# A two-layer attention and mixture kernel: the 96 contraction rows of keys and queries ordered by place in the head, then part

## The chip, the cores and the metric

The kernel runs on one core of one Trainium2 chip. The metric is device time in microseconds of one launch; several executions are timed and their median is given. A profile of one further execution, taken by the hardware profiler, has a time of its own.

## The reference, cut to what matters

The input `x` (4 batches x 256 tokens x 256 features) passes through four gated residual layers: a product with the context in FP8 rounding, a mixture of experts with small per-head matrices, a causal attention of 16 heads of 16 features whose keys and values are both the context, and a block-sparse feed-forward layer.

```python
x = x + tanh(g_xattn[0]) * L0_xattn(layernorm(x), ctx, mask)
x = x + tanh(g_ffn[0])   * L0_ffn(layernorm(x), ...)
x = x + tanh(g_xattn[1]) * L1_xattn(layernorm(x), ctx, ctx)
x = x + tanh(g_ffn[1])   * L1_ffn(layernorm(x), Wr, br, W1, W2)
```

The change is in the third layer. There, with `q` the normed tokens and `k` the context, both split into 16 heads of 16 features, the scores are

```python
scores = jnp.einsum('bhqd,bhkd->bhqk', q, kj) * SCALE
scores = jnp.where(causal[None, None], -jnp.inf, scores)
```

followed by a softmax and the product with the values.

## The kernel before, in words

**Scores from bf16 parts.** A score is a sum over only 16 features, and it is wanted in nearly float32 precision. The kernel splits every query and key value into three bf16 parts: high, middle (high part of the rest) and low (the rest of the rest). The products that count are six: high by high, high by middle, high by low, middle by high, middle by middle, low by high. They are laid along TensorE's contraction rows: 6 groups x 16 features = 96 rows (`KQ`). Before the change row `16 * k + d` holds feature `d` of group `k`. Three more rows (`KQ` to `KS`) carry the row maximum.

**Keys.** The context is reordered by ScalarE's `key_order` (L530: it reads contiguously and writes each head's features 8 float32 apart), transposed by TensorE, and cast to the three parts in `kpart` (L536, ScalarE). Once a part is there, SyncE's queue issues the key transfers (L351): each copies one part, 512 KB, from the 128 partitions of `kpart` to 16 partitions of `kst`, one group. Six transfers fill the 96 rows for all heads and batches. They are counted in `key_in`, for which TensorE waits once, before the first `row_scores`. Behind them on the same queue stands the load of W1 (L353), which ScalarE's cast to `W1_h` (L637) needs, after four `expert_gelu` calls in its program order.

**Queries.** For each batch `b` the six groups are made in `qparts` (tokens on partitions; per token and head 96 bf16 values), seen through the view `qpart` with dimensions (token tile, head, group, feature):

- `query_high` (ScalarE, L614): the high part, cast from `xn`, written to groups 0 to 2; 1536 elements per partition. For batch 0 this is done in pieces, `first_parts`, at L646 and L649.
- `query_rest` (GpSimd, L454; L465 for batch 0): the query minus its high part, which it reads from `qpart`.
- `query_middle` (VectorE for batch 1, L873 and L874, and for batch 0 in `first_middle`, L878 and L879; ScalarE for batches 2 and 3, L620): groups 3 and 4.
- `query_low` (GpSimd, L459; L469 for batch 0): the rest minus the middle part, read from `qpart`, written to group 5.
- `query_transposes` (TensorE, L1244): per head, 96 columns of `qparts` become 96 rows in PSUM; `query_copy` (ScalarE, L630) copies them to `qst`.

**Order.** After the mixture layer (`mix`, L1217) TensorE makes idle turns (L1139, matmuls of no use to the result), then batch 0's transposes. The rest runs in slots, an order written out by hand on every engine: `row_scores` (L1278, L1281) and VectorE's maximum (L916) for batch `s` in slot `s`; `scores` (L1302, L1303), the exponential (L679), GpSimd's triangle (L392) and `values` (L1316) one slot later; the feed-forward layer after that. Slot 0 has VectorE's `query_middle(1)` after its tenth row unit. Slot 1 has ScalarE's `query_high(3)` between two exponentials, and at its end `query_middle(3)` and the four copies of batch 3. The row maxima go to `qst` by three small DMAs (L365).

Of the kernel before, what the change touches and what calls it, by code (L numbers as in the profile page):

```python
# [30 lines left out]
TB = S // P  # L31
C = D // P
H, HD = 16, 16
# [10 lines left out]
KQ = 6 * HD  # L44
# [15 lines left out]
def gated_blocks(nc, x, ctx, mask, g_xattn, g_ffn, swT, sb, w1r, b1r, w2r, b2r, w3T, b3, wrT, br, W1T, W2T, out):  # L60
# [4 lines left out]
    def row(v):  # L65
        return v.rearrange("(a n) -> a n", a=1)

    with ExitStack() as es:
        def sbuf(name, shape, dt=F32):
            return es.enter_context(nc.sbuf_tensor(name, shape, dt))  # L70

        def sem(name):
            return es.enter_context(nc.semaphore(name))
# [6 lines left out]
        ident_b = sbuf("ident_b", [P, P], BF16)  # L80
# [67 lines left out]
        b2x = sbuf("b2x", [P, B])  # L148

        qparts = sbuf("qparts", [P, 2 * TB * H * KQ], BF16)  # L150
        qpart = qparts[:].rearrange("p (a t h k d) -> p a t h k d", a=2, t=TB, h=H, k=6)
        ones_rows = qparts[0:3 * 32, 0:C * S]
        prob = sbuf("prob", [P, NPROB, S + P])
        kpart = prob[:].rearrange("p a s -> p (a s)").bitcast(BF16).rearrange("p (k c s) -> p k c s", k=3, c=C)
        kst = sbuf("kst", [P, H, B * S], BF16)
# [75 lines left out]
        neg_made, key_in, ones_in = sem("neg_made"), sem("key_in"), sem("ones_in")  # L231
# [15 lines left out]
        def tiles(a, b):  # L247
            return a[:, TB * b:TB * (b + 1), :]
# [13 lines left out]
        def halves(b):  # L262

            return b + 2
# [17 lines left out]
        def query_bank(b, i):  # L282

            return (1, 5, 7, 3)[i] if b == 0 else 5 + i % 2
# [44 lines left out]
        @block.sync  # L329
        def _(sp):  # L330
            for b in range(2):
                sp.dma_start(tiles(x0, b), tiles(x_v, b)).then_inc(in_x[b], 16)
            for b in range(2):
                sp.dma_start(tiles(cx, b), tiles(ctx_v, b)).then_inc(in_ctx[b], 16)
            for b in range(B):
                sp.wait_ge(in_ctx[b], 16)
            sp.dma_start(mask_row, mask.rearrange("b o d -> o b d")).then_inc(in_mask, 16)
            sp.dma_start(swT_s[:], swT).then_inc(in_sw, 16)
            for a, v in ((w1_s[:, 0:HD], w1r), (w1_s[:, HD:HD + 1], b1r), (w2_s[:, 0:HD], w2r), (w2_s[:, HD:HD + 1], b2r)):
                sp.dma_start(a, v).then_inc(in_w12, 16)  # L340
            sp.dma_start(w3_s[:], w3T).then_inc(in_w3, 16)
            sp.dma_start(b3_s[:], row(b3).broadcast_to((P, D))).then_inc(in_b3, 16)
            sp.dma_start(sb_s[:], row(sb).broadcast_to((P, E0))).then_inc(in_sb, 16)
            sp.dma_start(br_s[:], row(br).broadcast_to((P, E1))).then_inc(in_br, 16)
            sp.dma_start(wr_s[:], wrT).then_inc(in_wr, 16)
            sp.wait_ge(rows_one, 1)
            sp.dma_start(kst[KQ:KS, :, :], ones_rows).then_inc(ones_in, 16)
            for part, groups in enumerate(((0, 3, 5), (1, 4), (2,))):
                sp.wait_ge((kh_done, km_done, kl_done)[part], 2)
                for k in groups:  # L350
                    sp.dma_start(kst[HD * k:HD * (k + 1), :, :], kpart[:, part, :, :]).then_inc(key_in, 16)  # L351
            sp.wait_ge(x1_done, B)
            sp.dma_start(raw_w, W1T.rearrange("p c n -> p (c n)")).then_inc(in_W1, 16)  # L353

            sp.wait_ge(W1_high, 1)
            sp.wait_ge(W1_low, C)
            sp.dma_start(raw_w, W2T.rearrange("p m n -> p (m n)")).then_inc(in_W2, 16)

            def neg_max_rows(b):

                sp.wait_ge(negT_done, b + 1)
                if b >= 3:
                    sp.wait_ge(score_ps, H * (b - 2))
                for n in range(3):
                    sp.dma_start(qst[b % 3][KQ + n:KQ + n + 1, :, :], negT[H * n:H * (n + 1), :]).then_inc(neg_rows[b], 16)  # L365

            def store(b):
                for t in range(TB * b, TB * (b + 1)):
                    sp.wait_ge(res_done, t + 1)
                    sp.dma_start(out_v[:, t, :], res[:, t, :]).then_inc(out_done, 16)  # L370

            for s in range(SLOTS):
                if s < B:
                    neg_max_rows(s)
                if s >= 3:
                    store(s - 3)
            store(B - 1)
            sp.wait_ge(out_done, 16 * T)
# [672 lines left out]
        def _(pe):  # L1051
# [175 lines left out]
            def query_transposes(b, i):  # L1227
                t, half = divmod(i, 2)
                pe.wait_ge(qpart_done, halves(b) if b else t + 1)
                if b == 0:  # L1230
                    pe.wait_ge(qm2_done, t + 1)
                    pe.wait_ge(qh2_done, t + 1)

                if b == 0 and i == 3:
                    pe.wait_ge(z_done, B)
                elif b == 1 and i < 2:
                    pe.wait_ge(qst_done, 4)
                elif b >= 1 and i >= 2:
                    pe.wait_ge(qst_done, 4 * b + i - 1)
                elif b >= 2:  # L1240
                    pe.wait_ge(negT_done, b - 1)
                    pe.wait_ge(qst_done, 4 * b)
                for h in range(8):
                    last = nc.tensor.transpose(PSB[0:KQ, query_bank(b, i), P * h:P * (h + 1)],  # L1244
                                               qpart[:, b % 2, t, 8 * half + h, :, :].rearrange("p k d -> p (k d)"), ident_b[:])
                last.then_inc(qT_ps, 1)

            down(0)
# [7 lines left out]
            pe.wait_ge(x2_done, 2)  # L1256
            idle_turns(6, 6)
            query_transposes(0, 0)
            query_transposes(0, 1)
            idle_turns(2, 6)  # L1260
            query_transposes(0, 2)
            query_transposes(0, 3)

# [228 lines left out]
```

## Time and profile before

| | |
|---|---|
| median of 3 runs | 220.37 us (219.25 to 222.29) |
| the profiled execution's own time | 221.88 us |
| its span, first to last instruction | 220.1 us |
| PE busy | 178.2 us (81%) |
| DVE busy | 139.6 us (63%) |
| ACT busy | 119.2 us (54%) |
| POOL busy | 99.2 us (45%) |
| mean granted TensorE clock | 0.946 |

PE is TensorE, DVE VectorE, ACT ScalarE, POOL GpSimd, SP SyncE. Busy time sums an engine's instructions; a matmul's end is modelled. The span leaves 221.88 - 220.1 = 1.8 us of the execution outside it. Times in the rows below count from the span's start. L351 is line 351 of the kernel before.

### The profile page before, as it was taken

Reading aid. Unit: us, or ns where it says so; the run is one execution under the profiler, and the core shown is the slowest. Engines: PE = TensorE matmul, PEld = TensorE weight load, DVE = VectorE, ACT = ScalarE, POOL = GpSimd, SP = SyncE. Lnnn points to the kernel's source line nnn. Section 1 sums busy time; section 2 is a strip of 40 time slices with the busy share of each in tenths; the row PEclk is TensorE's granted clock in tenths of the full one; section 3 lists DMA queues with packets and bytes.
Section 4 is the critical chain, followed back from the end, with each engine's and each line's share of the span. In section 5 each row is a group of like instructions: output and inputs, shape, how many; then the busy total and the mean of one; then the engine's idle time right before and its main releaser. Section 6 shows DMA issues by size and latency. Waiting matters only on the chain.

```text
span 220.1 us, 4746 instructions
## 1 busy us (share of the span) xinstructions
PE 178.2 (81%) x1773; PEld 135.9 (62%) x1773; DVE 139.6 (63%) x403; ACT 119.2 (54%) x206; POOL 99.2 (45%) x169
## 2 busy tenths in 40 slices
PE   0069749986899867789668889889996999979994
PEld 0046527663567526555455648778795787968893
DVE  4979595706569797787184985758466243755322
ACT  2696765453765966996684442573636635430220
POOL 7651011300687546495835323663447442650451
PEclk9999965699999996999996999999999699999999
DMA  6786999994000310000000000000100000000001
GB/s 197 218 346 147 112 113 112 111 133 142 4 3 1 132 63 0 5 3 2 5 0 0 3 5 3 1 0 4 31 24 0 3 24 6 20 0 27 25 0 48
DMA packets 6490, 11.42 MB, mean 52 GB/s; under 512 B 1700, under 2 KB 5188, under 8 KB 6085
## 3 DMA queue, kind: packets, MB, share of 16 engines
q1 hardware_dynamic: 5317, 10.08, 22.7%
q10 hardware_dynamic: 1088, 1.05, 1.4%
q8 instruction: 14, 0.23, 0.5%
q14 instruction: 7, 0.06, 0.1%
q0 software_dynamic: 64, 0.00, 0.1%
HBM read 6.74 MB, written 1.05 MB: 35 GB/s over the span
## 4 chain that ended last, share of the span: by engine, by line
PE 53%; DVE 20%; ACT 12%; issue 6%; POOL 4%; DMA 3%; SPq 1%; POOLq 0%; DVEq 0%; ACTq 0%
PE PS L1384 7%; PE PS L1316 5%; PE PS L1377 5%; PE PS L1302 4%; PE PS L1217 3%; DVE negm L916 3%; PE PS L1139 3%; PE PS L1080 3%; PE PS L1350 3%; DVE g_h L1008 2%; PE PS L1057 2%; PE PS L1278 2%; ACT swT_s L630 2%; ACT xn L523 2%; PE PS L1281 2%
## 5 line engine op out<-in xcount | busy, mean ns | idle before, releaser
L679 ACT ACTIVATE prob<-PS 128x384 f32<-128x384 f32 x64 | 28.1, 490 | 21.6 <-PE PS L1303 20.8
L916 DVE TENSOR_REDUCE negm<-PS 128x2 f32<-128x512 f32 (+1 forms) x48 | 31.8, 686 | 10.7 <-PE PS L1281 9.9
L506 POOL TENSOR_TENSOR g_l<-cx,g_h 128x256 fp32r<-128x256 f32 x32 | 23.5, 743 | 32.8 <-DVE g_h L1008 32.8
L392 POOL TENSOR_SCALAR_AFFINE_SELECT prob<-prob 128x256 f32<-128x256 f32 x64 | 24.9, 407 | 24.1 <-ACT prob L679 23.9
L694 ACT ACTIVATE cx<-PS 128x256 f32<-128x256 f32 x32 | 12.3, 384 | 37.2 <-PE PS L1377 26.2
L420 POOL TENSOR_TENSOR rstd<-vare,half_neg 128x2 f32<-128x2 f32 x16 | 11.1, 696 | 26.6 <-DVE vare L717 26.6
L1384 PE MATMUL PS<-W_h,g_h 128*128 128x256 f32 x64 | 20.3, 316 | 2.6 <-ACT cx L694 2.3
L1008 DVE CAST g_h<-cx 128x256 fp32r<-128x256 f32 x32 | 11.0, 350 | 14.7 <-ACT cx L694 14.4
L1278 PE MATMUL PS<-caus_b,ident_b 128*128 128x256 bf16 (+1 forms) x48 | 15.1, 314 | 4.9 <-DVE negm L916 3.8
L1384 PE MATMUL PS<-W_l,g_h 128*128 128x256 f32 x64 | 18.2, 284 | 0.0
L1384 PE MATMUL PS<-W_h,g_l 128*128 128x256 f32 x64 | 18.1, 283 | 0.0
L1377 PE MATMUL PS<-wT_h,W_h 128*128 128x256 f32 x64 | 17.9, 280 | 0.0
L1377 PE MATMUL PS<-wT_h,W_l 128*128 128x256 f32 x64 | 17.9, 280 | 0.0
L1377 PE MATMUL PS<-wT_l,W_h 128*128 128x256 f32 x64 | 17.9, 279 | 0.0
L630 ACT COPY swT_s<-PS 96x1024 bf16<-96x1024 bf16 x12 | 11.4, 1010 | 8.5 <-PE PS L1244 8.5
L1302 PE MATMUL PS<-swT_s,kst 99*128 99x256 bf16 x48 | 12.1, 282 | 4.6 <-ACT prob L679 3.8
L523 ACT ACTIVATE xn<-x,shift,rstd 128x256 f32<-128x256 f32 x20 | 10.9, 594 | 7.9 <-POOL shift L421 7.8
L1384 PEld LDWEIGHTS PS<-W_h,g_h 128*128 128x128 f32 x64 | 12.3, 192 | 4.6 <-ACT cx L694 3.0
L1316 PE MATMUL PS<-prob,vaug 128*32 128x256 f32 (+1 forms) x256 | 14.4, 344 | 0.6 <-DVE hT L937 0.6
L1057 PE MATMUL PS<-ident,kperm 128*128 128x128 f32 x16 | 4.2, 429 | 12.3 <-ACT kperm L530 12.3
L937 DVE COPY hT<-PS 128x256 f32<-128x256 f32 x16 | 6.7, 421 | 11.3 <-PE PS L1316 11.3
L1281 PE MATMUL PS<-kst,swT_s 96*128 96x128 bf16 (+1 forms) x96 | 13.7, 245 | 0.0
(205 smaller groups left out, 486.3 us busy)
## 6 DMA issues: line engine op xcount, KB each, us to landing
kst<-prob SPq DMA_DIRECT2D x6, 512.0 KB, 17.1
swT_s<-in_swT SPq DMA_DIRECT2D x1, 2048.0 KB, 7.9
x<-in_W1T SPq DMA_DIRECT2D x1, 1024.0 KB, 13.0
x<-in_W2T SPq DMA_DIRECT2D x1, 1024.0 KB, 4.9
out<-x SPq DMA_DIRECT2D x8, 128.0 KB, 1.8
x<-in_x ACTq DMA_DIRECT2D x2, 256.0 KB, 4.4
x<-in_x SPq DMA_DIRECT2D x2, 256.0 KB, 4.0
cx<-in_ctx SPq DMA_DIRECT2D x2, 256.0 KB, 6.2
```

The lines of the kernel that those rows point to most:

```text
L392: return nc.gpsimd.affine_select(out=ap, in_=ap, pattern=pattern, base=base, channel_multiplier=mul, compare_op=op, fill=fill)
L506: nc.gpsimd.tensor_tensor(g_l[:, m, :], gT[:, n % 2, :], g_h[:, m, :].bitcast(F32), ALU.subtract).then_inc(g_low, 1)
L630: nc.scalar.copy(qst[b % 3][0:KQ, 8 * half:8 * half + 8, P * t:P * (t + 1)], PSB[0:KQ, query_bank(b, i), :].rearrange("k (h s) -> k h s", ...
L679: nc.scalar.activation(prob[:, u % NPROB, :], PS[:, 3 + u % 2, 0:S + P], ACT.Exp, scale=ATT_SCALE).then_inc(exp_done, 1)
L916: nc.vector.tensor_reduce(to, PS[:, n % 2, :].rearrange("p (h k) -> p h k", k=keys), AX.X, ALU.max, negate=True).then_inc(max_done, 1)
L1008: nc.vector.tensor_copy(g_h[:, n % M1, :], gT[:, n % 2, :]).then_inc(g_high, 1)
L1278: nc.tensor.matmul(v[:, :, keys - P:keys], ident_b[:], caus_b[:].unsqueeze(1).broadcast_to((P, nh, P)), start=True, stop=False, skip_group ...
L1281: last = nc.tensor.matmul(v[:, j, :], qst[b % 3][0:KQ, h0 + j, P * t:P * (t + 1)], kst[0:KQ, key_at(h0 + j), S * b:S * b + keys], start=Fa ...
L1302: nc.tensor.matmul(bank[:, 0:S], kst[0:KS, key_at(h), S * b:S * b + P], qst[b % 3][0:KS, h, :], start=True, stop=True)
L1316: last = nc.tensor.matmul(PS[32 * j:32 * (j + 1), 2, P * kt:S], vaug[:, TB * b + kt, h, :], pr, start=(kt == 0), stop=(kt == TB - 1), skip ...
L1377: last = nc.tensor.matmul(to, l[:, c, P * m:P * (m + 1)], r[:, c, :], start=False, stop=(k == 3 * C))
L1384: last = nc.tensor.matmul(PS[:, result_bank(t), 0:D], l[:, m, tok], r[:, m, :], start=(m == 0 and n == 0), stop=(m == M1 - 1 and n == 2))
```

## The change

The contraction rows are reordered: row `6 * d + k` now holds feature `d` of group `k`, for keys and queries alike. The sums are over the same 96 products. Three places follow:

- the view `qpart` has its last two dimensions exchanged in memory, so that the 16 features of one group, one head, lie 6 bf16 values (12 bytes) apart where they lay side by side; every instruction that reads or writes `qpart` has this step. A second view, `qrows`, names the 96 values of a head in memory order.
- a key transfer writes partitions `k`, `k + 6`, ..., `k + 90` in place of 16 partitions in a row.
- the query transposes read `qrows`, 96 contiguous values as before.

```diff
         qparts = sbuf("qparts", [P, 2 * TB * H * KQ], BF16)
-        qpart = qparts[:].rearrange("p (a t h k d) -> p a t h k d", a=2, t=TB, h=H, k=6)
+        qrows = qparts[:].rearrange("p (a t h r) -> p a t h r", a=2, t=TB, h=H)
+        qpart = qparts[:].rearrange("p (a t h d k) -> p a t h k d", a=2, t=TB, h=H, d=HD)
...
                 for k in groups:
-                    sp.dma_start(kst[HD * k:HD * (k + 1), :, :], kpart[:, part, :, :]).then_inc(key_in, 16)
+                    sp.dma_start(kst[k:KQ:6, :, :], kpart[:, part, :, :]).then_inc(key_in, 16)
...
                 for h in range(8):
                     last = nc.tensor.transpose(PSB[0:KQ, query_bank(b, i), P * h:P * (h + 1)],
-                                               qpart[:, b % 2, t, 8 * half + h, :, :].rearrange("p k d -> p (k d)"), ident_b[:])
+                                               qrows[:, b % 2, t, 8 * half + h, :], ident_b[:])
```

## Rows read from the trace of the kernel before

**Rows 1.** The page: DMA rate in 40 slices, the last chain by engine.
```profile
GB/s 197 218 346 147 112 113 112 111 133 142 4 3 1 132 63 0 5 3 2 5 0 0 3 5 3 1 0 4 31 24 0 3 24 6 20 0 27 25 0 48
...
PE 53%; DVE 20%; ACT 12%; issue 6%; POOL 4%; DMA 3%; SPq 1%; POOLq 0%; DVEq 0%; ACTq 0%
```

**Rows 2.** Timeline of SP's issues: start us, us, engine, line, operation.
```profile
19.07 13.44 SPq L351 DMA_DIRECT2D kst<-prob  x6
41.15 0.35 SPq L353 DMA_DIRECT2D x<-in_W1T  x1
```

**Rows 3.** The page's DMA issues: KB each, median us from issue to landing.
```profile
kst<-prob SPq DMA_DIRECT2D x6, 512.0 KB, 17.1
...
x<-in_W1T SPq DMA_DIRECT2D x1, 1024.0 KB, 13.0
```

**Rows 4.** Timeline: the first instructions that need what was loaded.
```profile
58.50 1.91 ACT L637 CAST W_h<-x 128x2048 fp32r<-128x2048 f32 x1
...
73.88 0.38 PE L1278 MATMUL PS<-caus_b,ident_b 128*128 128x512 bf16 x1 [0.28 <-issue]
```

**Rows 5.** Chain of waits, 16 to 56 us: start us, us, what.
```profile
48.35 0.62 issue
```

**Rows 6.** Chain of waits, 64 to 113 us: start us, us, what.
```profile
71.37 0.89 PE PS L1244 x16
...
81.45 0.33 DVE qparts L873
81.79 0.35 DVE qparts L874
...
82.21 1.16 POOL qparts L459
...
87.32 0.07 ACT qparts L620
...
87.48 0.68 issue
...
95.23 0.53 ACT qparts L614
...
106.00 1.05 ACT qparts L620
...
107.12 1.17 POOL qparts L459
```

**Rows 7.** Timeline, 64 to 94 us: POOL and ACT; in brackets the idle time before.
```profile
70.05 1.30 POOL L469 TENSOR_TENSOR qparts<-hT,qparts 128x256 bf16<-128x256 f32 x2
...
84.42 1.92 ACT L630 COPY swT_s<-PS 96x1024 bf16<-96x1024 bf16 x2 [3.98 <-PE PS L1244]
...
85.06 1.15 POOL L454 TENSOR_TENSOR xn<-xn,qparts 128x512 f32<-128x512 f32 x1
```

**Rows 8.** ACT by line and shape: busy us, mean ns of one, idle before.
```profile
L614 ACT CAST qparts<-xn 128x1536 bf16<-128x1536 f32 x3 | 4.4, 1475 | 0.0
L530 ACT COPY kperm<-cx 128x512 f32<-128x512 f32 x4 | 4.1, 1121 | 0.0
...
L620 ACT CAST qparts<-xn 128x1024 bf16<-128x1024 f32 x2 | 2.1, 1035 | 0.0
...
L649 ACT CAST qparts<-xn 128x512 bf16<-128x512 f32 x2 | 1.1, 614 | 0.0
```

**Rows 9.** DVE by line and shape.
```profile
L878 DVE CAST qparts<-hT 128x256 bf16<-128x256 f32 x2 | 0.6, 288 | 0.0
...
L873 DVE CAST qparts<-xn 128x512 bf16<-128x512 f32 x1 | 0.4, 417 | 0.0
L733 DVE TENSOR_REDUCE same_s<-ident 128x8 f32<-128x128 f32 x1 | 0.4, 382 | 2.7 <-POOL ident_b L402 2.7
...
L737 DVE TENSOR_REDUCE head_of<-ident 128x8 f32<-128x128 f32 x1 | 0.3, 277 | 0.0
```

**Rows 10.** POOL by line and shape.
```profile
L459 POOL TENSOR_TENSOR qparts<-xn,qparts 128x512 bf16<-128x512 f32 x3 | 3.5, 1154 | 4.8 <-ACT qparts L620 2.7 <-DVE qparts L874 2.1
```

## Prediction

> **What bounds the kernel now.** I read the page first, for its last chain and its DMA rates; then SP's issues and where their data is first needed; then the chain of waits in order of time, around every instruction that touches `kst` or `qpart`; then the durations by shape.
>
> The chain is spread over the engines: PE has 53% of it, DVE 20%, ACT 12%, POOL 4%, and DMA only 3% [rows 1]. The reader is to see that no engine alone sets the end; what lengthens one link on this chain lengthens the whole.
>
> The key transfers look like the slow part. Six of 512 KB are issued from 19.07 us on, the last 13.4 us later [rows 2]; they take 17.1 us each in the median from issue to landing [rows 3], and from about 22 to 44 us (slices of 5.5 us) the DMA engines move only 111 to 113 GB/s, where one slice of loads had 346 [rows 1]. So 512 KB need 524,288 / 112,000 = 4.7 us, and six in a row 28 us: they end near 20.5 + 28 = 48.5 us. But the first matmul that waits for them, the first `row_scores`, starts at 73.88 us [rows 4]: 25 us of slack. Behind them on SP's queue stands the load of W1, issued at 41.15 and landed 13.0 us later [rows 2, 3], at 54.2 us; the cast that needs it starts at 58.50 [rows 4], in ACT's program order behind four `expert_gelu`. That is 4.3 us of slack. No engine waits for these transfers.
>
> The queries are the opposite case. Six instructions that write `qpart` are links of the chain [rows 6]: DVE's L873 and L874 (batch 1) from 81.45 us, POOL's L459 behind them, ACT's L620 for batch 2 at 87.32 (its row shows 0.07 us, the rest is in the 0.68 us of issue, until ACT's next instruction starts), ACT's L614 for batch 3 at 95.23 between two exponentials, ACT's L620 for batch 3 at 106.00, and POOL's L459 behind it at 107.12.
>
> **The change part by part.**
>
> *Key transfers.* No instruction is added, none is moved, no wait is added; six transfers write other partitions. They may get faster (bounds: 112 GB/s as now, 346 GB/s as the best slice, so 4.7 to 1.5 us each). What is late next is not they: they would end near 36 us, W1 would land some 8 us earlier, and both are waited for where they were. I cost this at 0. If they got slower, the cover is 25 us for the keys and 4.3 us for W1, so the six could take 4.3 us more together before anything moves.
>
> One gain is possible: at 48.35 us the chain has 0.62 us in which PE waits for nothing that the profile shows, in the middle of `route()`, while the DMA engines are full [rows 5]. Should that be PE's instructions coming in late behind the transfers, 0.6 us goes. Bounds 0 and -0.6; I take 0, as issue is 6% of the chain, 13 us over the whole span [rows 1], and gaps as long stand where the DMA engines are idle, as at 87.48 [rows 6].
>
> *Transposes and matmuls.* They read 96 contiguous values and 96 partitions as before: 0. The order of the 96 rows changes no count.
>
> *The writes and reads of `qpart`.* This is the cost. The features of a group now lie 12 bytes apart. The trace has no instruction with this step, so I bound each engine from the nearest rows.
>
> ACT: contiguous, L649 takes 614 ns for 512 elements, L620 1035 for 1024, L614 1475 for 1536: 0.84 ns per element and some 0.18 us besides [rows 8]. L530, also 512 elements from SBUF to SBUF but written 32 bytes apart, takes 1121 [rows 8]: 507 ns more, 0.99 ns per element, about twice the time. So the extra lies between 0 and 0.99 ns per element. I take half, 0.50: as an estimate, if what costs is a fresh stretch of memory for each element (at a step of 32 bytes each element has its own), at 12 bytes some elements share one with a neighbour. L614 then gains 1536 x 0.50 = 0.76 us (top 1.52), L620 1024 x 0.50 = 0.51 us (top 1.01).
>
> The Trainium skill has a rule here, and it is a result of its own. "Advanced Engine Details and Errata", Memory Cachelines, says that SBUF is reached in lines of 16 bytes and that two hits on a line are needed to hide its latency. At 12 bytes four elements lie on three lines and one line in three has two hits, so by that page the write costs something and less than at 32 bytes. The page "SBUF — State Buffer", Door 1, says in its note on these lines that one can stride for free up to 8 bf16 values. By that the cost is 0; it is the first rival below.
>
> DVE: reading 128 float32 values 32 bytes apart, L733 takes 382 ns; L737, the same count contiguous, 277 [rows 9]: 0.82 ns more per step. L873 (512 elements, 417 ns) and L878 (256, 288 ns) differ by 0.50 ns per element, so DVE moves two at a time [rows 9]. Bottom 0; top either 256 steps x 0.82 = 0.21 us, or one at a time, which at twice 0.50 is 512 x 0.50 = 0.26 us. I take half of the first, 0.105, twice (L873, L874): 0.21 us, top 0.52.
>
> POOL: L459 takes 1154 ns for 512 elements, 2.25 ns each [rows 10]. It reads one operand and writes its result with the new step. No row of POOL has a step. Bottom 0, top ACT's 0.99 ns for each of the two streams: 1.01 us. I take a quarter, 0.25 us, because 2.25 ns per element is already more than the (1121 - 180) / 512 = 1.84 ns of ACT's strided copy, so that part of a memory cost can lie beneath POOL's own work. "GPSIMD Engine Reference" of the Trainium skill, Performance pitfalls, says that GpSimd pays about half more per element (2.9 cycles for 1.9) when it reads SBUF with a step of over 8 bytes; by that L459 would gain some 0.58 us in place of 0.25, and the sum below 0.66 us.
>
> *What lies beside other work.* Batch 0's pieces (L646, L649, L465, L878, L879, L469): the transposes at 71.37 follow PE's own idle turns [rows 6], while the first L469 ends at about 70.7 [rows 7]: 0.6 us of cover. Two L646 (+0.13 each), two L465 and one L469 (+0.13 each on POOL), partly in parallel, move its end by about 0.5: hidden, and 0.4 us at the top of all bounds. L614 for batches 1 and 2 (76 to 80 us) is followed by 3.98 us in which ACT waits for the transposes of batch 1 [rows 7]: hidden. L454 for batch 2 ends at 86.21 [rows 7] and ACT comes to its L620 only at 87.32 [rows 6]: 1.1 us of cover for 0.25. L454 for batch 3 starts when POOL is free, beside ACT and PE: hidden.
>
> *The sum.* DVE 0.21, POOL 0.25, ACT 0.51 (L620, batch 2), 0.76 (L614, batch 3), 0.51 (L620, batch 3), POOL 0.25: 2.5 us. Behind each of these stand, in program order, PE's transposes or scores, ACT's copies and exponentials, and through them DVE's maxima; so I let all six carry through. Top: 0.52 + 1.01 + 1.01 + 1.52 + 1.01 + 1.01 = 6.1, with batch 0 6.5 us. Bottom: 0, or -0.6 with the issue gap.
>
> Against the profiled execution's own time this is 221.88 + 2.5 = 224.4 us (span 220.1 to 222.6, with the same 1.8 us around it). That execution stood 1.5 us above the median of 220.37; on the median's scale the forecast is 220.37 x 224.4 / 221.88 = 222.9 us, 1.1% slower. The three runs before span 1.4%; about 2% is what a measurement of this kernel can tell from no change, so I expect a small loss that falls within it.
>
> **The rivals.**
>
> *The step is free.* For it: 12 bytes is under half of the 32 of the rows from which I price, and no row has a smaller step. Against it: L530 and L733 both show steps costing. Time: 220.4, no change. By the note on SBUF lines cited above this is what happens.
>
> *The full price.* Each element pays what it pays at 32 bytes, on all three engines. For it: three of four elements still begin a stretch of their own. Against: POOL would have to pay on both streams on top of its own slow pace. Time: 220.37 + 6.1 = 226.5. It decides from 4.4 us on (2%), some 70% of the top; ACT's three links alone at full price give 3.5 us.
>
> *The other side: the DMA engines set free.* One mechanism: PE's fetch of instructions is held up behind the key transfers around 48.35 us. Price 0.62 us, at that place; it wins from the point where the strided links cost under 0.6 us together. For it: the DMA engines are full until 48.5 us. Against: issue gaps of this size stand elsewhere, as at 87.48, with the engines idle [rows 6]. With free steps: 219.7.
>
> *The change doesn't do what it says:* the transfers with a partition step run no faster, or slower. Nothing follows for the time until the six take 4.3 us more; then each further us delays W1's cast. Steps across partitions leave the runs within one as they were, so I give it little.
>
> **How the numbers follow.** Forecast, 1.0 to 4.4 us slower: 0.52. Free or nearly free (under 1 us): 0.21. Full price (over 4.4 us): 0.19. Freed DMA engines, at or below the time before: 0.05. The rest, transfers that got slower among it: 0.03. The predicted time is the forecast's, 222.9 us. The range from 219.9 to 226.0 leaves out part of the free case, the freed engines and the tip of the full price, 2 in 10. Slower by over 2% comes from the full price and slower transfers: 0.21. Faster by over 2% would need 4.4 us, for which no row has a source: 0.03. Within 2%: 0.76.
>
> **What would show it.** Mean times by shape: L614 near 2.2 us (1.48 free, 3.0 full), L620 near 1.55, L530 unchanged; L873 near 0.52; L459 near 1.4. The DMA rate between 22 and 44 us above 112 GB/s and the landing of a key transfer well under 17.1 us, with the first `row_scores` still gated by the copies of batch 0, near 73.9 us. From there the gap to the trace before grows in four places, at batch 1's middle and low part, batch 2's middle, batch 3's high, batch 3's middle and low. The prediction is wrong if L614 stays at 1.5 us, if the first `row_scores` moves by over half a us, if a link is lengthened and the chain passes around it, or if the stage before 55 us gets shorter.

## The result, and the profile after

The changed kernel takes 237.19 us in the median of 4 runs (236.99 to 240.08), the kernel before 220.5 (219.25 to 222.29, 4 runs): a ratio of 1.078 (95% interval 1.067 to 1.089). Forecast were 222.9 us and a range that ended at 226.0. The loss is almost seven times the one forecast (16.7 us for 2.5).

The page after. Of the chain, PE has 47%, ACT 17%, POOL 8%, where they had 53%, 12% and 4% [rows 1]; the key transfers land in 8.8 us instead of 17.1 [rows 3].

```profile
span 235.7 us, 4745 instructions
...
GB/s 214 193 357 123 221 219 108 89 0 4 3 1 178 4 0 0 4 3 0 7 0 0 0 3 4 3 1 3 1 37 14 0 10 15 25 0 25 24 0 45
...
PE 47%; ACT 17%; DVE 16%; POOL 8%; issue 7%; DMA 2%; POOLq 0%; DVEq 0%; SPq 0%; ACTq 0%
...
kst<-prob SPq DMA_DIRECT2D x6, 512.0 KB, 8.8
```

The durations by shape after, as in [rows 8 to 10] (lines are one higher: L615 is L614 of before).

```profile
L615 ACT CAST qparts<-xn 128x1536 bf16<-128x1536 f32 x3 | 16.0, 5322 | 0.0
L621 ACT CAST qparts<-xn 128x1024 bf16<-128x1024 f32 x2 | 7.2, 3596 | 0.0
L531 ACT COPY kperm<-cx 128x512 f32<-128x512 f32 x4 | 4.1, 1121 | 0.0
...
L875 DVE CAST qparts<-xn 128x512 bf16<-128x512 f32 x1 | 1.2, 1153 | 0.0
L874 DVE CAST qparts<-xn 128x512 bf16<-128x512 f32 x1 | 1.0, 1026 | 1.1 <-POOL xn L455 1.1
...
L460 POOL TENSOR_TENSOR qparts<-xn,qparts 128x512 bf16<-128x512 f32 x3 | 5.7, 1904 | 7.7 <-ACT qparts L621 7.7
L455 POOL TENSOR_TENSOR xn<-xn,qparts 128x512 f32<-128x512 f32 x3 | 4.2, 1399 | 6.7 <-ACT qparts L615 6.7
```

The reader is to see which lines moved. L531, the strided float32 write from which ScalarE was priced, did not. The bf16 writes did: L614 1475 to 5322 ns, L620 1035 to 3596, L873 417 to 1026, L874 to 1153, L459 1154 to 1904. On ScalarE that is (5322 - 1475) / 1536 = 2.50 ns more per element, where I took 0.50 and held 0.99 for the top; this is the term that was wrong. L455, which reads with the new step but writes float32 side by side, grew by 0.24 us (before it took 1.15 [rows 7]), L460, which writes with it, by 0.75.

The chain after, in the stretch that answers to [rows 6].

```profile
69.33 0.66 PE PS L1245 x8
...
74.73 5.23 ACT qparts L615
...
80.03 1.40 POOL xn L455
...
83.65 1.87 POOL qparts L460
...
89.59 0.28 ACT qparts L621
...
89.95 2.75 issue
...
100.70 0.69 ACT qparts L615
101.39 4.12 issue
...
117.11 3.52 ACT qparts L621
120.70 1.91 POOL qparts L460
```

Set beside [rows 6], the lead or lag of each link shows where the time came in. Batch 0's transposes start 2.0 us earlier than before. L460 starts 1.4 later, L621 2.3 later, L615 for batch 3 5.5, L621 for batch 3 11.1, L460 behind it 13.6, and the end is 15.6 later. From the first of these to the end that is 17.6 us. The six forecast links account for most of it: DVE 0.61 + 0.73, POOL 0.75 twice, ACT 2.56 twice and 3.85, together 11.8 us. Two more places are new on the chain, both of them forecast to be hidden. Timeline before:

```profile
66.36 3.72 PE L1217 MATMUL PS<-w_s,yT 128*128 128x256 f32 x16
...
78.01 1.15 POOL L454 TENSOR_TENSOR xn<-xn,qparts 128x512 f32<-128x512 f32 x1 [3.42 <-ACT qparts L614]
...
81.37 0.42 DVE L873 CAST qparts<-xn 128x512 bf16<-128x512 f32 x1
```

and after:

```profile
62.83 3.72 PE L1218 MATMUL PS<-w_s,yT 128*128 128x256 f32 x16
...
69.33 1.09 PE L1245 MATMUL PS<-ident_b,qparts 128*96 128x128 bf16 x16 [1.49 <-POOL qparts L470]
...
80.03 1.40 POOL L455 TENSOR_TENSOR xn<-xn,qparts 128x512 f32<-128x512 f32 x1 [6.75 <-ACT qparts L615]
...
81.46 1.03 DVE L874 CAST qparts<-xn 128x512 bf16<-128x512 f32 x1 [1.09 <-POOL xn L455]
...
86.68 1.92 ACT L631 COPY swT_s<-PS 96x1024 bf16<-96x1024 bf16 x2 [0.67 <-PE PS L1245]
```

- *Batch 0.* The mixture's last matmuls (L1217, L1218) run 3.5 us earlier in the changed kernel, and the transposes behind them only 2.0: PE waits 1.49 us for the first L470, the last of the pieces that it needs of batch 0. The kernel before has no such wait; its transposes follow the idle turns. These 1.5 us come on top of the 17.6.
- *Batch 1.* L615, at 74.73, grew by 3.85 us. The prediction hid it behind the 3.98 us in which ACT waits before its next copies [rows 7]. But that wait is for batch 1's transposes, which stand at the end of the same chain: L614, L454, L873, L874, L459, transposes. What covered L614 was the time from the end of L454 (78.01 + 1.15 = 79.16) to L873 at 81.45 [rows 6], 2.3 us in which DVE still had row maxima to take. L614 and L454 together grew by 4.1 us, and now DVE waits 1.09 us for L455, while ACT still has 0.67 us to spare.

TensorE waits more, and its granted clock shows it. By stretches of 4 us (its length; then busy us and instructions of PE, of PE's weight loads, of DVE, ACT and POOL; then granted clock, DMA share, GB/s), after:

```profile
82.00:86.00 4.00, 0.44 (x4) 0.44 (x5) 3.97 (x5) 4.00 (x1) 3.92 (x4) 0.78 0.00 0
86.00:90.00 4.00, 3.66 (x32) 3.19 (x31) 2.95 (x4) 3.33 (x6) 2.57 (x2) 0.50 0.00 0
...
102.00:106.00 4.00, 0.54 (x7) 0.25 (x5) 1.93 (x6) 4.00 (x2) 0.02 (x1) 0.84 0.02 4
106.00:110.00 4.00, 3.66 (x29) 2.50 (x33) 0.69 (x1) 3.87 (x8) 3.05 (x6) 0.50 0.00 0
```

and before:

```profile
82.00:86.00 4.00, 2.35 (x22) 2.07 (x22) 3.93 (x5) 1.58 (x2) 3.79 (x3) 0.70 0.00 0
86.00:90.00 4.00, 2.82 (x29) 2.11 (x27) 2.62 (x6) 4.00 (x7) 1.37 (x2) 0.88 0.00 0
...
102.00:106.00 4.00, 3.32 (x45) 1.72 (x47) 1.70 (x4) 3.18 (x8) 2.57 (x7) 1.00 0.03 6
106.00:110.00 4.00, 2.76 (x48) 1.89 (x40) 0.94 (x3) 2.02 (x4) 3.38 (x5) 1.00 0.02 4
```

While ACT writes for 5.3 us, PE is busy 0.44 or 0.54 of 4 us, and the stretch behind has a granted clock of 0.50 (1.2 GHz), where before it had 0.88 and 1.00. The first of the two pairs is the weaker one: the kernel before also has a low stretch behind batch 1's wait, 0.70 in this profile and 0.50 from 82 to 86 us in a second one (e8 below). The second pair stands: e8 has 1.00 there. From 62 to 126 us the mean granted clock is 0.83 after, against 0.95 in both profiles of before. So a long ACT instruction on the chain cost its own length and then slower matmuls; how many us the second part made is not shown.

### The profile page after: what moved, and what is told of

Same layout as the page of the kernel before. It is cut to its first block, busy times and chain, and to the rows that moved or that the text cites. A ratio compares the mean times of both kernels' runs of the same rounds, so it can differ in the third digit from the quotient of the medians.

```text
span 235.7 us, 4745 instructions
## 1 busy us (share of the span) xinstructions
PE 181.1 (77%) x1772; PEld 139.4 (59%) x1773; DVE 142.6 (61%) x403; ACT 138.8 (59%) x206; POOL 104.6 (44%) x169
## 4 chain that ended last, share of the span: by engine, by line
PE 47%; ACT 17%; DVE 16%; POOL 8%; issue 7%; DMA 2%; POOLq 0%; DVEq 0%; SPq 0%; ACTq 0%
PE PS L1385 7%; PE PS L1378 5%; PE PS L1317 5%; PE PS L1303 4%; PE PS L1245 3%; ACT swT_s L631 3%; ACT qparts L615 3%; POOL rstd L421 2%; PE PS L1351 2%; ACT xn L524 2%; POOL g_l L507 2%; PE PS L1282 2%; PE PS L1279 2%; DVE g_h L1009 2%; DMA x<-in_x 2%
## 5 line engine op out<-in xcount | busy, mean ns | idle before, releaser
L421 POOL TENSOR_TENSOR rstd<-vare,half_neg 128x2 f32<-128x2 f32 x16 | 12.9, 807 | 25.5 <-DVE vare L718 25.3
L1245 PE MATMUL PS<-ident_b,qparts 128*96 128x128 bf16 x128 | 13.3, 279 | 10.2 <-POOL qparts L460 8.3
L1279 PE MATMUL PS<-caus_b,ident_b 128*128 128x256 bf16 (+1 forms) x48 | 16.6, 346 | 5.7 <-DVE negm L917 4.6
L1245 PEld LDWEIGHTS PS<-ident_b,qparts 128*96 128x96 bf16 x128 | 12.2, 171 | 11.8 <-POOL qparts L460 8.9
L1303 PE MATMUL PS<-swT_s,kst 99*128 99x256 bf16 x48 | 12.6, 298 | 7.0 <-ACT prob L680 6.7
L615 ACT CAST qparts<-xn 128x1536 bf16<-128x1536 f32 x3 | 16.0, 5322 | 0.0
L1282 PE MATMUL PS<-kst,swT_s 96*128 96x128 bf16 (+1 forms) x96 | 15.0, 262 | 0.0
```

The source lines that it names most:

```text
L615: nc.scalar.copy(qpart[:, b % 2].rearrange("p t h k d -> p (t h) k d")[:, :, 0:3, :], q.broadcast_to((P, TB * H, 3, HD))).then_inc(qh_done, 1)
L1279: nc.tensor.matmul(v[:, :, keys - P:keys], ident_b[:], caus_b[:].unsqueeze(1).broadcast_to((P, nh, P)), start=True, stop=False, skip_group ...
L1282: last = nc.tensor.matmul(v[:, j, :], qst[b % 3][0:KQ, h0 + j, P * t:P * (t + 1)], kst[0:KQ, key_at(h0 + j), S * b:S * b + keys], start=Fa ...
L1303: nc.tensor.matmul(bank[:, 0:S], kst[0:KS, key_at(h), S * b:S * b + P], qst[b % 3][0:KS, h, :], start=True, stop=True)
```

## The experiments

**Which half of the change loses.** Two kernels do one half each.

```diff
e1_keys_only, against the kernel before
-  sp.dma_start(kst[HD * k:HD * (k + 1), :, :], kpart[:, part, :, :])
+  sp.dma_start(kst[k:KQ:6, :, :], kpart[:, part, :, :])
e2_queries_only, against the changed kernel
-  sp.dma_start(kst[k:KQ:6, :, :], kpart[:, part, :, :])
+  sp.dma_start(kst[HD * k:HD * (k + 1), :, :], kpart[:, part, :, :])
```

> The kernel before with only the key transfers changed to every sixth partition; the queries keep their old rows, so the scores pair rows that do not belong together (that part of the computation is changed). Theory: the strided queries are the whole loss and the faster transfers are worth nothing on the path, though the changed kernel reached its first batch-0 query norm at 62.80 us where the kernel before reached it at 66.33: 220.5 us, within 1%, key transfers landing in about 8.8 us instead of 17.1, L614 at 1.48 us. Rival: the faster transfers are what shortened the first 60 us, by 3.5 us: 217 us. Second rival: the partition step costs the later matmuls something: above 222 us.

> The changed kernel with the key transfers put back to 16 partitions in a row; the queries keep the step of 12 bytes, so the scores pair rows that do not belong together (that part of the computation is changed). Theory: all of the loss is here: 237.2 us, within 1%, L615 at 5.3 us, key transfers landing in 17 us. Rival (the transfers gave 3.5 us back in the changed kernel): 240.7 us.

Measured: e1 218.09 us, ratio to before 0.991 (0.987 to 0.995), so neither my 220.5 nor the rival's 217; e2 238.82 us, ratio 1.084 (1.077 to 1.090). The queries' step is the whole loss. The quick key transfers are a gain of some 0.9%, 2 us, which I had put at nothing; the 3.5 us of the rival are too much.

**What makes the writes dear.** Two layouts keep the computation and change the step, or the order of the writes.

```diff
e3_step6bytes, against the changed kernel (rows: two blocks of 48, in each by feature, then part of three)
-  qpart = qparts[:].rearrange("p (a t h d k) -> p a t h k d", a=2, t=TB, h=H, d=HD)
+  qpart = qparts[:].rearrange("p (a t h g d k) -> p a t h g k d", a=2, t=TB, h=H, g=2, d=HD)
-  sp.dma_start(kst[k:KQ:6, :, :], ...
+  sp.dma_start(kst[48 * (k // 3) + k % 3:48 * (k // 3) + 48:3, :, :], ...
e4_part_inner, against the changed kernel (ScalarE's copies of one value to several groups)
-  nc.scalar.copy(qpart[:, b % 2].rearrange("p t h k d -> p (t h) k d")[:, :, 0:3, :],
-                 q.broadcast_to((P, TB * H, 3, HD)))
+  nc.scalar.copy(qpart[:, b % 2].rearrange("p t h k d -> p (t h) d k")[:, :, :, 0:3],
+                 q.broadcast_to((P, TB * H, HD, 3)))
```

> Rows in two blocks of 48, within each by place in the head, then part of three: the features of a group lie 6 bytes apart instead of 12, the key transfers write every third partition of 48. Theory A, stretches of 16 bytes: two to three writes fall into each, as at a small step, so the cost nearly goes: L615 1.5 to 2.3 us, L621 1.0 to 1.6, time 220 to 225 us. Theory B, a 2-byte write that has its 4-byte word to itself costs some four ScalarE cycles whatever the step: L615 stays at 5.3 us, L621 at 3.6, time 237 us.

> The changed kernel, same places in memory, but ScalarE's copies that write several groups of the same values walk the group innermost: for each feature 3 (L615) or 2 (L621, L650) neighbouring bf16 values are written, then 12 bytes on. Theory A (stretches of 16 bytes): most neighbouring writes share one, L615 1.5 to 2.4 us, L621 1.3 to 2.0. Theory B (2-byte write alone in its 4-byte word is dear, a pair in one word is not): of L615's three values two share a word and one is alone, so 2.7 to 3.6 us; L621's two (groups 3 and 4) lie in two words, so it stays at 3.6. Time: A some 226 us, B 230 to 233 us.

e3: 223.77 us in the median of 4 runs that spread over 2.1% (220.45 to 225.11), so the time says little and the durations decide. The writes by shape:

```profile
L615 ACT CAST qparts<-xn 128x1536 bf16<-128x1536 f32 x3 | 8.3, 2758 | 0.0
...
L621 ACT CAST qparts<-xn 128x1024 bf16<-128x1024 f32 x2 | 3.8, 1898 | 0.0
```

e4: 225.64 us, ratio to before 1.028 (1.021 to 1.035):

```profile
L615 ACT CAST qparts<-xn 128x1536 bf16<-128x1536 f32 x3 | 5.7, 1914 | 0.0
...
L621 ACT CAST qparts<-xn 128x1024 bf16<-128x1024 f32 x2 | 3.8, 1899 | 0.0
```

Theory B falls: at 6 bytes every value still has its 4-byte word to itself, and the cost halved. Theory A is right in kind, and in e3 above its upper bound. The fixed part of a write was 0.18 us in the prediction (0.184 from L649 and L614: 614 - 512 x 0.841 ns). Without it L615 takes 3.35 ns per element at 12 bytes and 1.68 at 6. In e4 it takes 1.13 ns per element, 3.38 ns for each group of three, and L621 3.35 ns for each pair. One value, two or three: 3.35 ns per 12 bytes.

e4 changes nothing but ScalarE's order of writing, and it takes back 11.5 of the 16.7 us. By links it returns 3.4 us at L615 for batch 3 and 1.7 at each L621, 6.8 in all. In its trace the new link at batch 1 is gone (L874 starts straight behind a row maximum), while batch 0's wait for L470 is still there, 1.50 us. How the other 4.7 us divide between batch 1 and PE's slower matmuls is not shown.

**The price by step.** 33 copies of 256 values on otherwise idle engines.

> The kernel before with 33 copies added behind its end, each 256 float32 values read in a row: on ScalarE, then VectorE, then GpSimd, written as bf16 2, 4, 8, 12, 16 and 32 bytes apart and as float32 4, 8, 12, 16 and 32 bytes apart (they are read for their durations alone; the time of the whole says nothing). ScalarE has so far shown 0.84 ns per element for bf16 side by side, 1.68 at 6 bytes, 3.35 at 12, and 1.83 for float32 at 32 bytes. Theory C, the write pays for the distance it moves on, 12 bytes in 3.35 ns: bf16 at 8 bytes 2.2 ns, 12 3.35, 16 4.5, 32 4.5 or 8.9; float32 at 12 bytes also about 3.3 ns, which leaves its 1.83 at 32 bytes unexplained. Theory D, it is the 2-byte value: every bf16 write that doesn't fill a larger unit with its neighbours is dear, float32 is not: bf16 at 8 to 32 bytes 3.3 to 4.5 ns, float32 at 12 bytes 1.7 to 1.9, at 8 bytes 0.8 to 1.7. On VectorE and GpSimd the same ordering, GpSimd's own 1.9 ns or so per element covering the small steps.

ScalarE, bf16 at 2, 12 and 16 bytes, then float32 at 12 and 16 (min/median/max ns of one, start):

```profile
L709 ACT CAST qparts<-xn x1: 397/397/397, 213.6 to 213.6; 128x256 bf16<-128x256 f32 x1
...
L709 ACT CAST qparts<-xn x1: 1049/1049/1049, 215.4 to 215.4; 128x256 bf16<-128x256 f32 x1
...
L709 ACT CAST qparts<-xn x1: 1321/1321/1321, 216.4 to 216.4; 128x256 bf16<-128x256 f32 x1
...
L712 ACT COPY qparts<-xn x1: 548/548/548, 220.0 to 220.0; 128x256 f32<-128x256 f32 x1
...
L712 ACT COPY qparts<-xn x1: 652/652/652, 220.6 to 220.6; 128x256 f32<-128x256 f32 x1
```

All three engines, ns of one copy of 256 values:

| step, bytes | 2 | 4 | 8 | 12 | 16 | 32 |
|---|---|---|---|---|---|---|
| ScalarE bf16 | 397 | 489 | 771 | 1049 | 1321 | 1290 |
| ScalarE float32 | | 406 | 423 | 548 | 652 | 652 |
| VectorE bf16 | 280 | 313 | 450 | 593 | 745 | 703 |
| VectorE float32 | | 295 | 297 | 338 | 392 | 397 |
| GpSimd bf16 | 398 | 468 | 752 | 1033 | 1315 | 1251 |
| GpSimd float32 | | 400 | 409 | 520 | 633 | 641 |

The time rises with the step up to 16 bytes and then stands still. So what is paid goes by the number of 16-byte stretches touched (or by the distance up to 16 bytes, which these steps don't tell apart): (1321 - 184) / 256 = 4.44 ns each for bf16, (652 - 184) / 256 = 1.83 for float32 on ScalarE. Both my theories were half right: C's distance, ending at 16 bytes, and D's dear 2-byte value, 2.4 times the float32. At 12 bytes three stretches serve four values, and 0.75 x 4.44 = 3.33 ns is what L615 showed. L531 pays the float32 price, 1.83 ns, to the digit.

"Advanced Engine Details and Errata" of the Trainium skill, Memory Cachelines, names lines of 16 bytes; this table agrees, in the 16 bytes at which the rise ends. The Trainium skill's note in "SBUF — State Buffer", Door 1, by which one may stride for free up to 8 bf16 values, does not hold for these writes: 4 values (8 bytes) cost 771 ns for 397, and 8 values the most.

**A layout that avoids the price.** The two blocks of e3 with e4's order: each visit to a stretch writes all its neighbours.

```diff
e6_block_inner, against e3_step6bytes
-  nc.scalar.copy(....rearrange("p t h g k d -> p (t h) g k d")[:, :, 0, 0:3, :], q.broadcast_to((P, TB * H, 3, HD)))
+  nc.scalar.copy(....rearrange("p t h g k d -> p (t h) g d k")[:, :, 0, :, 0:3], q.broadcast_to((P, TB * H, HD, 3)))
```

> The two blocks of 48 rows of the run with the 6-byte step, with ScalarE's copies walking the group innermost as well: L615 writes 48 values in a row per head, L621 and L650 pairs 6 bytes on. Theory: a stretch costs about 3.35 ns per 12 bytes however many values are written into it, so 6 bytes with two values cost what two values cost anyway: L615 1.48 us, L621 1.04 to 1.2, L650 0.61 to 0.7, L460 1.17, and the key transfers stay quick (180 GB/s and more). Time: that of the keys alone, 218.1 us, plus under 0.7 us for VectorE's and the first pieces: 218 to 219, faster than both kernels. Rival (a cost per copy, not per stretch): 222 us and more.

Measured: 219.46 us (216.65 to 219.88, 11 runs), a little above the 218 to 219 expected; ratio to before 0.993 (0.989 to 0.997). L615 is back at its old time, L621 near it:

```profile
L615 ACT CAST qparts<-xn 128x1536 bf16<-128x1536 f32 x3 | 4.4, 1475 | 0.0
L621 ACT CAST qparts<-xn 128x1024 bf16<-128x1024 f32 x2 | 2.2, 1089 | 0.0
```

It leaves nothing of the computation out, keeps most of the gain of quick keys, and is faster than both kernels, by 0.7% against the one before: clear of zero, but within 2%.

**Where the gain of quick keys comes from.** Two kernels add slow traffic beside `route()` to the kernel with only the keys changed; one is the kernel before once more.

```diff
e7_dma_at_route, against e1_keys_only, behind the load of W1
+  for part in range(3):
+      sp.dma_start(kst[P - HD:P, :, :], kpart[:, 0, :, :]).then_inc(more_in, 16)
+      sp.wait_ge(more_in, 16 * (part + 1))
e9_backlog_at_route, in the same place
+  for n, to in enumerate(spare):
+      sp.dma_start(to, kpart[:, 0, n % 2, 512 * (n // 4):512 * (n // 4) + 512]).then_inc(more_in, 16)
```

> The kernel with only the key transfers changed, with three slow transfers added behind the load of W1: each 512 KB to 16 partitions in a row that nobody reads, as slow as the old key transfers, one after the other from about 43 us to 60 us; the scores again pair rows that do not belong together. Theory: busy DMA engines hold up PE's instructions inside route(): its 128 matmuls, one stretch of 3.1 us in the kernels with quick keys, break in two with a gap of 0.6 to 1.9 us as with slow keys, and the time is 219.5 us or so against 218.1. Rival (the gain of quick keys is PE's clock or chance): route() in one stretch, 218.1 us.

> The kernel before once more, for a second profile of it. Theory: a gap in route() of 0.6 us or more as in the first; whether the mask matmuls (L1080) at 19 us run at 0.43 us each, as in the first, or at 0.23, as in three of the other four kernels, shows whether that is chance. Rival: no gap in route().

> As the run with three slow transfers beside route(), but a backlog in place of one at a time: behind the load of W1 seven transfers of 128 KB to 16 partitions in a row that nobody reads (spare rows of kst, g_h, g_l, qparts) are issued without waiting for one another, some 0.55 us apart from 41 us on, 0.9 MB, about 8 us of traffic at the old 112 GB/s; the scores again pair rows that do not belong together. Theory E, it is the backlog on the 16 engines that holds up what PE needs in route(): the stretch of 128 matmuls breaks with a gap of 0.6 to 1.7 us, and the time is about 1 us above that of the kernel with only the keys changed (ratio to before 0.996 against 0.991). Rival: no gap, ratio 0.991; then the gap of the kernels with old key transfers is not a matter of traffic in those microseconds, and its cause stays open.

e8, a single run: 219.21 us. Its chain through `route()`:

```profile
43.48 2.34 PE PS L1114 x86
45.83 1.60 issue
47.43 0.91 PE PS L1114 x20
```

The gap of [rows 5] is there again, longer: 1.60 us for 0.62; e2, with slow keys too, has 1.58. In e1, e3, e4, e6 and the changed kernel, all with quick keys, the 128 matmuls run in one stretch. e8 also bears on the early lead: its mask matmuls (L1080) ran at 0.23 us from one to the next as in e1 and the changed kernel, where the first profile of before had 0.43, and its `route()` starts at 43.5 us with slow keys, where that profile had 46.1 and the changed kernel 43.4; with quick keys, e4 and e6 have 45.1 and 45.3 and the slow mask matmuls. So of the 3.5 us by which the changed kernel led at the end of its mixture layer, 2.8 stood before `route()` and differ from one execution to the next whatever the keys; 0.6 are the gap.

e7: 219.64 us, ratio to before 0.990 (0.985 to 0.995), no gap in `route()`, though the DMA engines are full there (share 1.12 from 46 to 48 us). So my theory fell: busy engines with one transfer in flight held up nothing here. e9: 221.85 us, ratio 1.004 (0.999 to 1.010). Its chain has no gap in `route()` either, though the engines are full there too (1.10 from 46 to 48 us), but one in the next stage, `up()`:

```profile
55.20 0.68 PE PS L1203 x20
55.88 1.38 issue
57.26 1.11 PE PS L1203 x38
```

So theory E missed in place and size: it asked for a gap in `route()`. A gap of the same sort came later, 1.38 us, and the gain is gone with it: 1.3% against e1, 2.8 us. The gap isn't where the traffic is: from 56 to 58 us the DMA engines move nothing; the last of the seven transfers, issued at 44.2 us, took 12.0 us to land. What the runs show is that the gap goes with a backlog of slow transfers: the four profiles with slow keys and e9 have one, the six others have none. That the backlog opens it is argued from this and not shown. What PE waits for in these gaps, between two matmuls of one loop and for no semaphore, no run shows, and the gap accounts for about half of the 2.8 us.

## Why the prediction was wrong

*The key transfers cost nothing.* Right in that nobody waits for them: `row_scores` stayed gated by batch 0's copies (it starts at 72.03 us instead of 73.88, what is left of the early lead), and W1 landed in 4.9 us instead of 13.0, while its cast still starts straight behind the `expert_gelu` calls. Wrong in the value of the gap: I took 0 between 0 and -0.6 and gave the freed engines 0.05. The gap is 0.6 to 1.7 us in profiles with slow keys, and e1 gained 2 us. That I weighed it by one profile, the one with the shortest gap of four (e5, made from the kernel before, has 1.70), was the error.

*The writes of `qpart`: this step failed.* The price per element was taken from L530, a float32 write, as the top, and half of it for 12 bytes. Half was near the truth for float32, where 12 bytes cost (548 - 406) / 256 = 0.55 ns extra, and low for bf16, where 12 bytes cost (1049 - 397) / (1290 - 397) = 0.73 of the extra at 32. The larger error is the type: the writes are bf16, and a 16-byte stretch costs 4.44 ns with 2-byte values where it costs 1.83 with float32. So L614 gained 3.85 us instead of 0.76 (top 1.52), L620 2.56 instead of 0.51 (top 1.01). L530 looked like the worst case, with a stretch of its own for every value, and was the cheap kind. The bounds held only for its type, and the text said nothing of the type.

*VectorE and GpSimd.* DVE's top of 0.26 each was passed (0.61 and 0.73): L733 was a read of float32. POOL gained 0.75, between the 0.25 taken and the top of 1.01. The rule of the Trainium skill cited from "GPSIMD Engine Reference" put 0.58 on the read; the read alone (L455) shows 0.24, the rest comes with the write.

*What lies beside other work.* Two of the covers failed. For batch 0, 0.6 us was to hide a delay of 0.5 (0.4 was added for it at the top). From the first query norm to the end of the first L470 it is now 6.5 us where it was 4.4: 2.1 more, of which PE waited 1.49. For batch 1 the wrong wait was taken for the cover: ACT's 3.98 us stand behind the very chain that L614 begins, and the true cover, DVE's 2.3 us, was less than the 4.1 us by which L614 and L454 grew. At the forecast price (0.76 us for L614) it would have held, so the misreading alone would have cost nothing. That all six links would carry through was right, and it was not the end: the chain also paid for matmuls at a granted clock of 0.50 behind the long waits of PE.

*The rivals.* Of the four, "full price" was nearest in kind, at 226.5; a price per stretch decided, as it said, but the bf16 one: ACT's extra was two and a half times its top. "Free" is ruled out by e5. The freed DMA engines: e1 has such a gain, 2 us for the 0.62 of the rival, and the gap at that place is part of it at most. That e6 comes to 219.46 where this rival had 219.7 with free steps is luck in the number.

## What to carry to other kernels

Price a strided write from a row of the same type and the same kind of access; if there is none, the range has to be open at the top, because a float32 row says nothing about bf16. Where bf16 values must lie apart, let the innermost loop of the write visit neighbours (e4, e6): here the price went by 16-byte stretches visited, not by values. And a cover worked out from the old durations holds only while the covered instruction is shorter than it; when a price may be off by several times, test each cover against the top of the range. Ask of each cover who waits for the covered result: a wait that ends with that result is no cover.

## What the runs showed of the hardware that was not expected

- A write cost 4.4 ns per 16-byte stretch for bf16 values and 1.83 for float32 on ScalarE, and on GpSimd nearly the same ((1315 - 398) / 256 = 3.6 ns above side by side, ScalarE (1321 - 397) / 256 = 3.6). VectorE's copies paid half per value, (745 - 280) / 256 = 1.8 ns.
- The six key transfers move 219 to 221 GB/s in the two slices of the page that they fill in the changed kernel, and 111 to 113 in those of the kernel before [rows 1].
- In the five profiles with a backlog of slow DMA traffic PE has a gap of 0.6 to 1.7 us at a place where it waits for no semaphore; with slow transfers one at a time (e7) it has none. The cause is open.
